# Selective scan with two norms on eight cores: 1/sigma, mean/sigma and one delta*B product moved within their engines' order

## The edit

Three pieces of work move within the order of their engine; no instruction is added or removed. On ScalarE, in tile m = 5, the two small operations that make 1/sigma stand ahead of two copies of the next chunk's projection and not behind them. On VectorE, -mean/sigma is made behind the scans of pair 5 and not ahead of them. In all tiles with five products on VectorE (m = 5 to 12 of each chunk), the fifth delta*B product stands between the two scans of pair 3 and not behind both; mean_var, which stood ahead of it, is now behind it.

```diff
@@ scalar_program, slot
             if 0 <= g + 1 < TILES:
                 delta_psum(g + 1)
+            if post and m == 5:
+                rstd(0, c - 1)
             if ahead and 5 <= m <= 7:
                 u_copy(c + 1, 2 * m - 8)
                 u_copy(c + 1, 2 * m - 7)
-            if post and m == 5:
-                rstd(0, c - 1)
             for n in range(12, 16):
                 exp(n)
@@ vector_program
-        def scans(g, p):
+        def scans(g, p, both=(0, 1)):
...
-            for j in range(2):
+            for j in both:
                 n = 2 * p + j
@@ vector_program, slot loop
             if on:
-                scans(g, 3)
+                scans(g, 3, (0,))
+                if dve_pairs(g) == 5:
+                    times_b(g, 4)
+                scans(g, 3, (1,))
             if live(rc):
                 stats(1, rc, rq, 1)
             if m == 5 and live(c - 1):
                 mean_var(0, c - 1)
             if on:
-                if dve_pairs(g) == 5:
-                    times_b(g, 4)
                 scans(g, 4)
-            if m == 5 and live(c - 1):
-                mean_scaled(0, c - 1)
             if m == 0 and live(c - 2):
                 mean_var(1, c - 2)
             if on:
                 scans(g, 5)
+            if m == 5 and live(c - 1):
+                mean_scaled(0, c - 1)
             if m == 0 and live(c - 2):
                 mean_scaled(1, c - 2)
```

## The program it belongs to

```python
def step(h, inp):                       # over 4096 positions
    d_t, b_t = inp
    h = jnp.exp(A * d_t[..., None]) * h + d_t[..., None] * b_t[:, None, :]
    y = jnp.einsum('bdn,bn->bd', h, b_t)
    return (h, y)
...
x = _layernorm(x + _L0_attn_ref(x, ...), axis=-1)
x = _layernorm(x + _L0_ffn_ref(x, ...), axis=-1)
# _layernorm(x): (x - mean) / sqrt(var + eps)
```

## Baseline

| | us |
|---|---|
| median of 3 runs | 3844.32 (3839.06 to 3860.43) |
| the profiled execution | 3842.26 |
| its span, slowest core (6) | 3840.7 |
| spans of the 8 cores | 3816.5 to 3840.7 |
| GpSimd (POOL) busy | 3454.5 (90%) |
| VectorE (DVE) busy | 3372.1 (88%) |
| TensorE (PE) busy | 2633.2 (69%) |
| ScalarE (ACT) busy | 2491.7 (65%) |
| the 2048 scans (L906), two groups | 1394.6 and 1082.0 |
| GpSimd h*B (L1073) | 2398.5 |

### Profiler output for the unedited kernel

The page is one execution under the profiler, slowest core; times in us unless marked ns, Lnnn a source line. Parts: engine busy times, 40 slices in busy tenths (PEclk is TensorE's granted clock), DMA queues, the critical chain, the costliest instruction groups (busy, mean ns, idle before and its releaser), DMA issues.

```text
span 3840.7 us, 52504 instructions; the slowest of 8 cores (3816.5 to 3840.7 us)
## 1 busy us (share of the span) xinstructions
PE 2633.2 (69%) x11374; PEld 1353.0 (35%) x11520; DVE 3372.1 (88%) x3336; ACT 2491.7 (65%) x4020; POOL 3454.5 (90%) x1551
## 2 busy tenths in 40 slices
PE   2545655768666776767767776767767786856767
PEld 0212222433433343423433343423533343422445
DVE  0378998999999999999999999999999999999921
ACT  1467775577666776577666777577666776566613
POOL 1399999999999999999999999999999999999910
PEclk7657755889978887889978897879977897768879
DMA  8565423222332224223241224223242224212223
GB/s 115 125 90 114 97 61 114 63 61 73 103 104 52 74 79 131 71 49 87 81 126 46 79 79 128 71 52 84 77 125 55 76 66 111 80 21 60 60 99 121
DMA packets 416232, 322.39 MB, mean 84 GB/s; under 512 B 310176, under 2 KB 335140, under 8 KB 407216
## 3 DMA queue, kind: packets, MB, share of 16 engines
q1 hardware_dynamic: 401536, 293.18, 27.8%
q0 software_dynamic: 14384, 25.83, 5.4%
HBM read 318.21 MB, written 42.75 MB: 94 GB/s over the span
## 4 chain that ended last, share of the span: by engine, by line
DVE 26%; issue 25%; POOL 19%; PE 13%; DMA 7%; ACT 7%; SPq 1%; DVEq 1%; POOLq 0%; ACTq 0%
DVE s_h L906 20%; POOL s_hb L1073 14%; PE p_d L467 9%; POOL s_bp L1064 5%; PE p_Y L467 4%; DVE s_bd L887 4%; ACT p_a L641 3%; DMA s_cd<-cd_bf 2%; DMA s_state<-s_h 2%; DVEq L93 1%; DMA s_B<-xd_row 1%; ACT L641 1%; DVE s_stat L948 1%; DMA s_win<-win_bf 1%; ACT L682 1%
## 5 line engine op out<-in xcount | busy, mean ns | idle before, releaser
L1073 POOL TENSOR_TENSOR s_hb<-s_h,s_B 128x1024 fp32r<-128x1024 f32 x1024 | 2398.5, 2370 | 143.5 <-DVE s_h L906 91.9
L641 ACT ACTIVATE p_a<-s_dl,s_A 128x512 f32<-128x512 f32 x2048 | 1399.7, 688 | 831.4 <-DVE s_h L906 829.1
L906 DVE TENSOR_TENSOR_SCAN s_h<-p_a,s_state,s_bd 128x512 f32<-128x512 f32 x1152 | 1394.6, 1262 | 25.8 <-DVE s_bd L887 15.5
L467 PE MATMUL p_Y<-s_hb,s_identr 128*128 128x512 f32 x2048 | 922.5, 539 | 717.6 <-POOL s_hb L1073 715.9
L906 DVE TENSOR_TENSOR_SCAN s_h<-p_a,s_state,s_bp 128x512 f32<-128x512 f32 x896 | 1082.0, 1261 | 41.7 <-ACT p_a L641 16.6
L1064 POOL TENSOR_TENSOR s_bp<-s_dl,s_B 128x1024 f32<-128x1024 f32 x448 | 1062.2, 2372 | 0.0
L887 DVE TENSOR_TENSOR s_bd<-p_dl,s_B 128x1024 f32<-128x1024 f32 x576 | 683.1, 1204 | 147.3 <-ACT p_dl L662 144.0
L467 PEld LDWEIGHTS p_Y<-s_hb,s_identr 128*128 128x128 f32 x2048 | 402.4, 233 | 1068.0 <-issue 1037.4
L467 PE MATMUL p_d<-s_xbf,s_win 128*128 128x512 bf16 x976 | 281.4, 430 | 103.4 <-DMA s_win<-win_bf 63.9
L467 PE MATMUL p_d<-s_xbf,s_wz 128*128 128x512 bf16 x960 | 337.2, 458 | 16.5 <-ACT s_x1T L730 6.9
L467 PE MATMUL p_d<-s_wb,s_u 128*128 128x256 bf16 x2048 | 318.2, 310 | 0.0
(11 more groups left out here) (63 smaller groups left out, 1936.3 us busy)
## 6 DMA issues: line engine op xcount, KB each, us to landing
s_win<-win_bf SPq DMA_DIRECT2D x128, 256.0 KB, 4.9
s_wz<-win_bf SPq DMA_DIRECT2D x128, 256.0 KB, 2.9
s_B<-xd_row SPq DMA_DIRECT2D x64, 512.0 KB, 5.0
s_wb<-wout_bf SPq DMA_DIRECT2D x32, 1024.0 KB, 5.2
s_wk<-wk_bf SPq DMA_DIRECT2D x64, 512.0 KB, 4.5
s_wb<-wr_bf SPq DMA_DIRECT2D x32, 1024.0 KB, 5.4
s_cd<-cd_bf SPq DMA_DIRECT2D x128, 128.0 KB, 2.7
s_state<-s_h SPq DMA_DIRECT2D x1024, 1.0 KB, 1.8
```

The source lines that it names most:

```text
L467: return pe.matmul(out, lhsT, rhs, start=first, stop=last, skip_group_check=True)
L641: act.activation(p_a[(g * N + n) % 3][:], s_dl[g % 2][:], AF.Exp, scale=s_A[:, i:i + 1]).then_inc(a_exp, 1)
L906: dve.tensor_tensor_scan(out=h_of(g, p)[:, j, :], data0=p_a[(g * N + n) % 3][:], data1=b_of(g, p)[:, j, :], initial=s_state[:, i:i + 1], o ...
L1073: pool.tensor_tensor(out=s_hb[q % 2][:], in0=h_of(g, p)[:], in1=s_B[p][:], op=OP.mult).then_inc(g_hb, 1)
```

## Measured

The kernel needs nearly the same time, 0.47% less.

The changed kernel takes 3824.82 us (median of 15 runs, 3818.62 to 3843.83) against 3842.49 us before (15 runs): ratio 0.9953, 95% interval 0.9935 to 0.9971, about 18 us or 0.47% faster. The forecast was 3832 us with a range of 3820 to 3846.

A forecast was written before the change was run, and what follows sets the result against it. The prediction took GpSimd to bound steady tiles, VectorE close behind, and VectorE to set the tile making the first norm. Seven such tiles at 1.65 us gave 11.5 us, other five-product tiles perhaps 1 us: 3832 us, range 3820 to 3846.

The forecast's parts named there:

- The norm tile: Tile where the first norm is made: 2.03 + 0.31 - 0.7 = 1.65 us off VectorE, which sets its 29.23 us length.
- Seven such tiles at the same price: Seven tiles in which the first norm is made, each 1.65 us shorter: 7 x 1.65 = 11.5 us.
- GpSimd idles 1.55 us behind VectorE's last scan of the norm tile, so nearly all of the gain reaches it: In the tile making the first norm, GpSimd idles 1.55 us behind VectorE's last scan, so nearly all 1.65 us should reach it.
- The other five-product tiles: Five-product tiles without the first norm: removed stalls (15.5 us in 50 cases) become waiting for GpSimd, worth perhaps 1 us.
- GpSimd bounds, VectorE is close behind: Steady tiles: of 25.75 us between two gates, GpSimd is busy for all 25.75 and VectorE for 25.22.
- The delayed scan does no harm: One scan ends 1.1 us later, but GpSimd takes up that pair some 4 us after it is ready; nothing starves.
- some 4 us: Time after the delayed scan's pair is ready before GpSimd takes it up, against a scan ending 1.1 us later.
- The strongest way to the other side: Later scan and crowded decays delay gate and TensorE's sums; GpSimd's waits grow 0.4 us in all 56 such tiles: 3855 us.
- The sum: Whole kernel: 11.5 us from seven tiles making the first norm, plus perhaps 1 us from the other five-product tiles.
- the 0.5% that was called most likely: Whole kernel slightly faster, most likely by less than 0.5%; chances: faster 0.17, within 0.5% 0.79, slower 0.04.

## Afterwards

### Why the prediction was right in direction and range, and where a term was mis-sized

The main cause of the measured outcome: VectorE lost 28.6 us of idle time in its own order, 12.9 us of waiting for 1/sigma and 15.7 us of stalls behind the fifth product, and GpSimd, which sets the pace of the steady part, stood still 16.2 us less for it: 52.5 us of idle time before and 36.3 us after between the first gate and the last (mean of 8 cores). The time between the gates fell by the same 16.2 us, 3460.8 to 3444.6. VectorE's scans also overlapped the instruction ahead more where no wait stood between them, which took 5.0 us off its busy time (3305.3 to 3300.3 us). What of these 33.6 us did not shorten the kernel went into other waits of VectorE, mainly 12.7 us more for TensorE's sum at the gate and 4.5 us more for decays. Each half was tried alone: the product's move took 9.5 us off the time between the gates, the two norm moves 8.1 us. Over the timed executions, on dies with a mean granted clock of 0.80 or more, the mean span of a core fell by 11.8 us with the product's move, 11.5 us with the norm moves and 14 us with the whole change. By that measure each half alone brings most of the gain, and the two overlap. Of the 16.2 us, 10.0 us lie in the norm tiles and 6.2 us in the tiles m = 6 to 12.

**The norm tile: 1.65 us forecast, 1.62 us measured.** The forecast for the tile in which the first norm is made (m = 5) took away 2.03 us of waiting for 1/sigma and 0.31 us of stall behind the fifth product, and gave back 0.7 us for a scan that waits for its decay, since ScalarE alternates 1.24 us of normalizing and 0.69 us of decay there. The tile went from 29.23 to 27.61 us, and the wait given back was 0.82 us. The parts: product alone 0.41 us, the two norm moves alone 1.21 us; together 1.62 us. Of the 0.41 us, 0.31 us is the stall, and 0.10 us is overlap: with the same 33 instructions VectorE was busy 26.88 us in this tile before and 26.78 us after, and just as long with the product's move alone. The forecast's terms add up to 1.64 us. That it met 1.62 us so closely is in part luck, as the wait given back was 0.12 us longer than assumed and the overlap, 0.10 us, was not in the sum.

**Seven such tiles at the same price: the count was off.** In the last chunk with scans there is no chunk ahead, so the two copies don't stand before 1/sigma; that tile was 27.95 us long already and came to 27.61 us. Six tiles at 1.62 us and one at 0.34 us make 10.1 us, not the 11.5 us of the sum.

**"GpSimd idles 1.55 us behind VectorE's last scan of the norm tile, so nearly all of the gain reaches it": right.** In the seven norm tiles GpSimd's idle time went from 10.6 to 0.6 us, for VectorE's scans and for TensorE's sums that followed them late: 10.0 us, where the tiles became 10.1 us shorter.

**The other five-product tiles: 1 us forecast, 6 us measured. This is the step that failed.** The prediction held that in tiles m = 6 to 12 the stall of 0.31 us that the moved product removes would only become waiting for GpSimd. GpSimd's idle time in these tiles fell from 28.1 to 21.9 us over seven chunks. With the product's move alone it fell to 20.5 us, with the norm moves alone to 25.9 us, so it is mostly the product's doing. The mean span of a core, 11.8 us shorter with the product's move alone, is also far from the 2 or 3 us that the forecast's view leaves for that move. The reading "GpSimd bounds, VectorE is close behind" was true by 0.05 us only. Such a tile took VectorE 25.45 us at the shortest, and GpSimd needs 25.50 us for its 11 operations:

```profile
2143.00 2.37 POOL L1065 TENSOR_TENSOR s_bp<-s_dl,s_B 128x1024 f32<-128x1024 f32 x1
...
2156.90 11.63 POOL L1074 TENSOR_TENSOR s_hb<-s_h,s_B 128x1024 fp32r<-128x1024 f32 x5
2168.50 2.34 POOL L1065 TENSOR_TENSOR s_bp<-s_dl,s_B 128x1024 f32<-128x1024 f32 x1
```

(GpSimd's timeline in the changed kernel: 2168.50 - 2143.00 = 25.50 us with no idle, 11 operations at 2.32 us from start to start.) With 0.05 us to spare VectorE could hardly get ahead again after the long norm tile, and GpSimd ran up against it: in the tiles 6, 8, 10 and 11 GpSimd waited 1.09 us a chunk for scans, 7.6 us over seven chunks. At 25.06 us VectorE gains 0.44 us on GpSimd in each tile, and those waits went to 0.09 us a chunk. A little came back as waits for TensorE (2.92 to 3.04 us a chunk). The same lead can also shorten the waits for TensorE: in the changed kernel with the fifth product halved, VectorE was 0.54 us lighter in each of 56 tiles, GpSimd waited 7.3 us less for TensorE, and 8.2 us came off between the gates. But that is only 8.2 of 30 us, so GpSimd is the floor of these tiles and VectorE decides how often it is held up.

Read by gates alone these tiles seem to gain more, 8.9 us (1279.0 to 1270.1), with 2.8 us given back in the other tiles. GpSimd's idle time in those others moved by 0.2 us only (13.9 to 13.7): the gate is VectorE's, and it moved ahead of GpSimd's work in the five-product tiles and fell back to it in the four-product ones.

**The delayed scan does no harm: right.** One scan of pair 3 ends 1.1 us later in every five-product tile. GpSimd's waits for VectorE fell, so no pair came late for it. In the five-product tiles of chunks 1 to 7 GpSimd begins with that pair at the least 1.3 us after its second scan ended (2.5 us before); the median is 2.7 us (3.9 us before, the "some 4 us" of the forecast). The strongest way to the other side, 3855 us through longer waits of GpSimd for TensorE, did not open: with the change they are 32.1 us, before 36.0 us.

**The sum.** 11.5 us in the norm tiles and 1 us in the others were forecast, 10.1 and 6 us were measured. One term was too large and the other much too small, and the time stayed in the range. The gain of 0.47% lies just inside the 0.5% that was called most likely.

**What of the change was needed.** Either norm move alone takes 1.2 to 1.3 us from the norm tile: 1/sigma early alone leaves it at 27.95 us, mean/sigma late alone at 28.02 us, both at 28.02 us. When mean/sigma is early, the wait left over is 0.75 us for 1/sigma; when it is late, it is 0.82 us for a decay. The same lag of ScalarE is paid in one place or the other. With mean/sigma put back and the rest of the change kept, the norm tile took 27.53 us against 27.61 us.

What stays open: the product's move alone was timed at a ratio of 0.9957 (0.9942 to 0.9972), some 16.5 us on the slowest core, nearly the 0.9953 of the whole change, while a core in the mean gained 11.8 us and its profiled execution shows 9.5 us between the gates. The start and the end of the program, where nothing was changed, took from 360 to 370 us in the profiled executions. With one profiled execution of each kernel the record doesn't tell how much of the whole gain is due to each half, only that neither half is the whole (alone they leave the norm tile at 28.82 and 28.02 us, together at 27.61 us) and that the two alone add up to more than the whole: 23 against 14 us by the mean spans, 17.6 against 16.2 us between the gates.

### What to carry to other kernels

When two engines run at nearly the same pace per tile, work out each one's minimum (25.50 and 25.45 us here) before calling one of them the bound: a difference of 0.05 us is no slack, and 0.4 us taken from the second engine still pays, because it can get ahead again after each long tile. Check a forecast of small gains against the idle time of the pacing engine, summed by cause and by place: what is not in it can't be gained. When two moves aim at one wait, test them singly: here both norm moves together shortened the tile no more than either one.

### What the runs showed of the hardware

- A VectorE scan that needs the product made by the instruction just ahead on the same engine started with 0.31 us of idle time; with one other scan between them there was none, and the norm tile was 0.41 us shorter (29.23 to 28.82 us), 0.10 us of it less busy time. The Trainium skill, "VectorE: DVE Perf Modes", section "The DRAIN you can't avoid", reports eight copies as taking the same time with a semaphore after each as with one after the last, "the semaphore costs nothing extra here". That bears on the signalling alone, and the trace doesn't speak against it: the product signals its semaphore in both orders of this kernel, and the 0.31 us stand only where the scan that waits for that signal comes right behind it.
- GpSimd's operations are reported at 2.37 us each but follow each other at 2.32 us from start to start, and 11 of them took 25.50 us and not 11 x 2.37 = 26.1 us. By the Trainium skill, "Perfetto Trace Analysis", section "GPSIMD Engine Instruction", a GpSimd span is to be read from the start-to-start spacing of consecutive instructions and not from the reported duration. The trace agrees: with the reported durations VectorE (25.45 us) would look half a microsecond faster than GpSimd and not 0.05 us.
